# A quantized linear layer: all rounding passes of a group on VectorE in one linked run, GpSimd with the roots alone

### What is the reference?

```python
def _mx_quantize(t, eps=1e-30):
    rows, K = t.shape
    blocks = t.reshape(rows, K // BLOCK_SIZE, BLOCK_SIZE)
    scales = jnp.maximum(jnp.max(jnp.abs(blocks), axis=-1) / FP6_E2M3_MAX, eps)
    q = _nearest_on_grid(blocks / scales[..., None], _GRID)
    return (q, scales)
...
xq, xs = _mx_quantize(x2)
wq, ws = _mx_quantize(w2)
xd = (xq * xs[..., None]).reshape(x2.shape)
wd = (wq * ws[..., None]).reshape(w2.shape)
out = xd @ wd.T + bias
```

### What was edited?

The five passes that GpSimd made for each group are issued on VectorE, in the order of the computation, each linked to the one before by a semaphore. A group is rounded to its end before the next is normalised; the moments of the group after next and the addition of the group before stand between two groups. GpSimd makes the roots. There are two buffers instead of three.

```diff
--- before.py
+++ after.py
@@ -1333,69 +1333,54 @@
 
     NBL = D // MX_BLOCK
     norm = Norm(nc, ctx, "ql_norm", G, r, buffers=2)
-    acts = [Fp6(sb, f"act{p}", G * NBL) for p in range(3)]
+    acts = [Fp6(sb, f"act{p}", G * NBL) for p in range(2)]
     tokens = [f.x[:, :, :].rearrange("p (g b) w -> p g (b w)", g=G) for f in acts]
     wd = r.fp6_weight.x[:, :, :].rearrange("p b w -> p (b w)")
     xdT, wdT = sb("xdT", [D, G, T]), sb("wdT", [D, D])
-    order_s, pool_order_s = sem("dve_order"), sem("pool_order")
+    order_s = sem("dve_order")
     wdT_psum, wdT_ready = sem("wdT_psum"), sem("wdT_ready")
-    scales_ready, divided, rounded, off_ready, middles_found = sem("scales_ready"), sem("divided"), sem("rounded"), sem("off_ready"), sem("middles_found")
+    normalised = sem("normalised")
     xd_ready, xdT_psum, xdT_ready, y_psum, x_done = sem("xd_ready"), sem("xdT_psum"), sem("xdT_ready"), sem("y_psum"), sem("x_done")
     b_wd, b_xdT, b_y = r.bank[0:3]
-    STEPS = range(-2, NG + 1)
-
-    def group(n):
-        return 0 <= n < NG
-
     class Quantized(Following):
         def gpsimd(self, pool):
-            g_ = nc.gpsimd
-            order = Chain(g_, pool_order_s)
-            for t in STEPS:
-                n = t + 1
-                if group(n):
-                    pool.wait_ge(scales_ready, n + 1)
-                    acts[n % 3].divide(g_).then_inc(divided, 1)
-                n = t
-                if group(n):
-                    pool.wait_ge(rounded, n + 1)
-                    acts[n % 3].take_off(g_).then_inc(off_ready, 1)
-                if group(t + 2):
-                    norm.take_rstd(pool, t % 2, t + 2)
-                if group(n):
-                    pool.wait_ge(middles_found, n + 1)
-                    acts[n % 3].lower(g_, order.link).then_inc(xd_ready, 1)
+            for n in range(NG):
+                norm.take_rstd(pool, n % 2, n)
 
         def vector(self, dve):
             v = nc.vector
             order = Chain(nc.vector, order_s, sem("settled"))
-            for t in STEPS:
-                n = t + 1
-                if group(n):
-
-                    dve.wait_ge(norm.rstd_ready, n + 1)
-                    after(dve, xdT_psum, n - 2)
-                    order.link(norm.apply(n % 2, [tokens[n % 3][:, k, :] for k in range(G)], [r.x[:, n * G + k, :] for k in range(G)]))
-                    acts[n % 3].take_scales(v, order.link).then_inc(scales_ready, 1)
-                n = t
-                if group(n):
-                    dve.wait_ge(divided, n + 1)
-                    acts[n % 3].round(v, order.link).then_inc(rounded, 1)
-                n = t + 2
-                if group(n):
-
-                    after(dve, scales_ready, n - 1)
-                    x_final(dve, n * G + G - 1)
-                    norm.take_moments(order, n % 2, [r.x[:, n * G + k, :] for k in range(G)])
-                n = t
-                if group(n):
-                    dve.wait_ge(off_ready, n + 1)
-                    acts[n % 3].find_middles(v).then_inc(middles_found, 1)
-                n = t - 1
-                if group(n):
-                    dve.wait_ge(y_psum, n + 1)
-                    four = slice(n * G, n * G + G)
-                    v.tensor_tensor(r.x[:, four, :], r.x[:, four, :], b_y[:, :].rearrange("p (g d) -> p g d", g=G), ALU.add).then_inc(x_done, 1)
+            link = order.link
+
+            def moments(n):
+                after(dve, normalised, n - 1)
+                x_final(dve, n * G + G - 1)
+                norm.take_moments(order, n % 2, [r.x[:, n * G + k, :] for k in range(G)])
+
+            def add_x(n):
+                dve.wait_ge(y_psum, n + 1)
+                four = slice(n * G, n * G + G)
+                v.tensor_tensor(r.x[:, four, :], r.x[:, four, :], b_y[:, :].rearrange("p (g d) -> p g d", g=G), ALU.add).then_inc(x_done, 1)
+
+            moments(0)
+            moments(1)
+            for n in range(NG):
+                act = acts[n % 2]
+                dve.wait_ge(norm.rstd_ready, n + 1)
+                after(dve, xdT_psum, n - 1)
+                norm.apply(n % 2, [tokens[n % 2][:, k, :] for k in range(G)], [r.x[:, n * G + k, :] for k in range(G)]).then_inc(normalised, 1)
+                dve.wait_ge(normalised, n + 1)
+                link(act.take_scales(v, link))
+                link(act.divide(v))
+                link(act.round(v, link))
+                link(act.take_off(v))
+                link(act.find_middles(v))
+                act.lower(v, link).then_inc(xd_ready, 1)
+                if n + 2 < NG:
+                    moments(n + 2)
+                if n > 0:
+                    add_x(n - 1)
+            add_x(NG - 1)
             dve.wait_ge(x_done, NG)
 
         def scalar(self, act):
@@ -1417,7 +1402,7 @@
 
                 pe.wait_ge(xd_ready, n + 1)
                 for k in range(G):
-                    last = m.transpose(b_xdT[:, T * k:T * k + T], tokens[n % 3][:, k, :], r.ident[:, :])
+                    last = m.transpose(b_xdT[:, T * k:T * k + T], tokens[n % 2][:, k, :], r.ident[:, :])
                 last.then_inc(xdT_psum, 1)
                 pe.wait_ge(xdT_ready, n + 1)
                 after(pe, x_done, n)
```

### What did one profiled run look like?

How to read it: one execution, slowest core, us unless ns; L and a number is a source line. 1 busy time by engine, 2 the same in 40 slices (tenths; PEclk the granted TensorE clock), 3 DMA queues, 4 the chain that set the end, 5 groups by cost and what they waited for, 6 DMA issues and landing times. The chain is left out here.

```text
span 768.7 us, 16021 instructions
## 1 busy us (share of the span) xinstructions
PE 554.2 (72%) x5295; PEld 454.9 (59%) x5296; DVE 497.3 (65%) x1306; ACT 357.6 (47%) x908; POOL 411.2 (53%) x516
## 2 busy tenths in 40 slices
PE   1683599976999932669998420999837899982596
PEld 1572498855677721446777310788735577772596
DVE  5763755667998688389887650455546898876132
ACT  2141165525787710157777100555403588850263
POOL 4421333336886456568755474365615777547144
PEclk9895599988999965589999655999969699995698
DMA  3387000019990000398000011222130000003231
GB/s 101 84 247 225 0 2 0 0 41 166 167 157 4 2 1 0 87 229 180 2 2 2 26 49 59 60 75 75 44 109 1 1 3 15 15 17 104 69 100 41
DMA packets 58023, 49.22 MB, mean 64 GB/s; under 512 B 5256, under 2 KB 52046, under 8 KB 57947
## 3 DMA queue, kind: packets, MB, share of 16 engines
q1 hardware_dynamic: 53790, 40.86, 24.7%
q0 software_dynamic: 3872, 7.40, 2.9%
q10 hardware_dynamic: 288, 0.02, 0.0%
HBM read 20.19 MB, written 28.13 MB: 63 GB/s over the span
## 5 line engine op out<-in xcount | busy, mean ns | idle before, releaser
L821 POOL TENSOR_TENSOR at_exps<-at_exps,at_rtotal 128x1232 f32<-128x1232 f32 x48 | 107.9, 2248 | 68.9 <-DVE at_rtotal L879 68.5
L899 ACT ACTIVATE at_pT<-banks 77x512 f32<-77x512 f32 x192 | 103.6, 589 | 30.5 <-PE banks L956 30.5
L956 PE MATMUL banks<-ident,at_exps 128*77 128x128 f32 x768 | 108.2, 286 | 6.8 <-ACT at_pT L899 3.9
L956 PEld LDWEIGHTS banks<-ident,at_exps 128*77 128x77 f32 x768 | 87.7, 152 | 33.4 <-issue 25.7
L865 DVE TENSOR_REDUCE at_mx<-banks 128x16 f32<-128x1232 f32 x48 | 68.7, 1430 | 29.0 <-PE banks L1029 28.8
L871 DVE TENSOR_TENSOR at_exps<-banks,at_mx 128x616 f32<-128x616 f32 x96 | 72.2, 793 | 1.6
L878 DVE TENSOR_REDUCE at_total<-at_exps 128x16 f32<-128x1232 f32 x48 | 68.4, 1425 | 2.6 <-ACT at_exps L936 2.6
L1521 POOL DMA_INDIRECT gf_y_rows<-gf_y,gf_target x46 | 45.3, 985 | 40.9 <-DVE gf_y L1638 27.9
L936 ACT ACTIVATE at_exps<-at_exps 128x616 f32<-128x616 f32 x96 | 64.2, 718 | 4.5 <-DVE at_exps L871 4.5
L963 PE MATMUL banks<-at_pT,at_v_wide 77*32 77x128 f32 x1536 | 62.7, 282 | 0.0
L1026 PE MATMUL banks<-at_k_wide,at_qT 32*128 32x308 f32 x384 | 41.0, 497 | 21.5 <-DVE at_exps L871 15.6
(11 more groups left out here) (393 smaller groups left out, 1350.6 us busy)
## 6 DMA issues: line engine op xcount, KB each, us to landing
gf_scratch<-blank SPq DMA_DIRECT2D x19, 520.0 KB, 13.3
sf_scratch<-blank SPq DMA_DIRECT2D x9, 1028.0 KB, 19.1
gf_rows<-gf_scratch SPq DMA_DIRECT2D x23, 130.0 KB, 2.2
sf_rows<-sf_scratch SPq DMA_DIRECT2D x19, 128.5 KB, 2.0
raw_L_W<-in_L_ffn_W SPq DMA_DIRECT2D x1, 2048.0 KB, 11.1
L_W<-in_L_ffn_W SPq DMA_DIRECT2D x2, 1024.0 KB, 8.0
at_exps<-gf_y_rows SPq DMA_DIRECT2D x4, 512.0 KB, 6.0
L_We<-in_L_ffn_We SPq DMA_DIRECT2D x1, 1024.0 KB, 6.8
```

Source lines behind the costliest of these rows:

```text
L821: p_.tensor_tensor(e[:, :, :], e[:, :, :], spread(rtotal[n % 2][:, :], 2, S), ALU.mult).then_inc(probs_ready, 1)
L899: s.activation(pT[:, Q4 * k:Q4 * k + Q4, :], b_pT[k % 2][0:S, :], ACT.Copy).then_inc(pT_ready, 1)
L956: last = m_.transpose(b_pT[k % 2][0:S, T * i:T * i + T], exps[n % EB][:, Q4 * k + i, :], r.ident[:, :])
```

### How long did it take before?

| | |
|---|---|
| median of 3 runs | 768.48 us (767.82 to 774.82) |
| the profiled execution | 770.33 us, span 768.7 us |
| busy: PE, PEld, DVE, ACT, POOL | 554.2, 454.9, 497.3, 357.6, 411.2 us |
| the stage of the quantized linear layer | 266.5 to 317.5 us |

### What happened to the run time?

New time over old: 0.9941, so faster.

| | before | after |
|---|---|---|
| median, both timed together, 20 runs each | 770.1 us | 765.41 us |
| ratio, 95% interval | | 0.9941 (0.9924 to 0.9958) |
| span of the profiled execution | 768.7 us | 763.8 us |
| the stage, first normalise to end of last addition | 51.00 us | 44.65 us |
| busy in the stage: DVE, POOL | 36.37, 28.43 us | 38.96, 3.57 us |

The ratio is 4.5 us of 770.1 (3.2 to 5.9). It is faster, by less than 1%. The 768.48 us of the kernel before that the forecast started from was the median of three runs; timed together with the changed kernel it is 770.1.

What follows compares the result with a forecast made beforehand. Dependences between VectorE and GpSimd, not either engine's work, were taken to fill the 51.0 us stage. Groups 35.5, moments 2.7, additions 1.4 and tail 4.9 gave 44.5, saving 6.5, less 1 for the root: 763.0 us, range 760.0 to 766.3.

Steps and rivals of the forecast that it cites:

- The sum for the stage: First normalise to last addition to x: 35.5 + 2.7 + 1.4 + 4.9 = 44.5 us instead of 51.0, saving 6.5.
- four groups of 8.9 us: In the stage: each group's passes from normalise to last three, all on VectorE, take 8.9 us; 35.5 for four.
- two moments: Between groups: the moments of groups 2 and 3 stand on VectorE, 1.35 us each.
- two additions: Between groups: two of the additions to x stand on VectorE, 0.7 us each.
- tail of 4.9: From the end of the last rounding pass to the end of the last addition, 4.9 us stay.
- mask and step: In each group on VectorE: 0.78 us together, the step alone estimated at 0.36, as the mask takes.
- The step from the stage to the kernel: Behind the stage: what follows starts earlier by the gain; TensorE's clock can move the rest by a microsecond or two.
- The term for the root: Next group's root beside the normalise may hold VectorE up, up to 1 us in three groups; 1 us taken off.
- The way to the other side: Each of 11 linked passes a group costs some 0.4 us more, 17.6 in all, overlap not repaid; near 780 us.

### Why was the prediction right?

**The outcome in one line.** With all passes on VectorE the stage falls from 51.00 to 44.65 us, because GpSimd's long passes no longer hold VectorE's passes up (a normalise from 4.00 us to 1.11, in two groups, and others by less), and because no hand-over keeps VectorE waiting between groups. The main cause is the hold-up by GpSimd, about 10 us of VectorE's time before. In the changed kernel, passes put back on GpSimd for which nobody waits lengthened the stage by 7.75 us, all of it in three normalises (from 1.1 to 3.96, 3.39 and 3.68 us), and the kernel by 8.4 us (median against median); at 52.40 us that stage is longer than the 51.00 before the change. Where the three last passes alone went to VectorE, the stage gained 5.13 us of the 6.35, with the normalises at 1.11. With the divide and the subtraction alone there, the two long normalises stayed at 4.00 and the stage grew by 0.85 us.

**The sum for the stage was right.** It was laid out as four groups of 8.9 us, two moments, two additions and a tail of 4.9, in all 44.5 us; 44.65 were measured. The terms held to within a few tenths, and what they missed cancelled: a group took 9.06 us from the start of its normalise to the end of its last pass (296.41 to 305.47 for the last), 0.7 more over four groups, of which mask and step account for most (0.43 us each where 0.36 had been put down); the moments and additions between groups took 3.5 us where 4.1 had been; the tail took 4.90 (305.47 to 310.37). Each moved pass took 0.69 us. One reading was slightly off and is not in the sum: GpSimd's three last passes took 3.7 us with their gaps in the kernel before, and 3.6 was stated.

**How more work takes less time.** Twenty passes of 0.69 us add 13.8 us to VectorE. They are paid for by hold-ups that go (2.9 in each of two normalises, 0.7 in each of three steps, and 0.7 to 0.9 in each of three passes of the last group, 10.3 us) and by the second group's moments, 1.2 us, which now run ahead of the stage while VectorE waits for the first root. That leaves VectorE 2.3 us more busy by these rounded terms, and 2.6 were measured. The stage is shorter all the same, because VectorE's idle time falls from 14.6 to 5.7 us; 2.85 of these 8.9 are in the wait ahead of the last addition (6.47 us, now 3.62), as the last group's three last passes no longer run on GpSimd while VectorE is idle. An engine that looks 71% busy in a stage can take more work and be done sooner, when part of its busy time is hold-up.

**The Trainium skill on this point.** "SBUF — State Buffer", section "SBUF: two separate sides", says that VectorE and GpSimd have one pair of ports in common, that the one that starts first holds it for its whole length while the other blocks, and that on VectorE's side this concerns instructions in a two-port mode, or with two inputs in SBUF against a GpSimd instruction that reads SBUF. The traces agree for GpSimd's passes of 128x512: the four pieces of a normalise take 1.11 us together alone and 4.00 beside three such passes, and a rounding with two inputs in SBUF 1.42 instead of 0.69. VectorE's reduction (0.69 us from 304.96 in the kernel with passes put back, beside the last of them), its moments (0.86), and its addition with one input in PSUM (0.68 us from 301.44 in the kernel before, beside a GpSimd pass from 301.60) were not lengthened. The traces do not agree for the root, as the next paragraph shows.

**One term was wrong.** I took off 1 us because the next group's root, now beside a normalise, might hold it up as the long passes do. It did not: the root of 1.02 us from 286.70 stood beside a normalise of 1.11 us from 286.83, and the other roots of the stage (1.01 us from 265.93 and from 276.45) beside normalises of 1.11 and 1.08. That term measured 0.

**The step from the stage to the kernel hid an error of the other sign.** The prediction let everything behind the stage start earlier by the stage's gain, and left a microsecond or two to TensorE's clock without a term for it. It forecast a gain of 5.5 us; the stage gained 6.35, the kernel 4.5 (3.2 to 5.9). The term for the root, 1 us too pessimistic, stood in for about half of that loss, by accident. Of the 2.4 us between the forecast 763.0 and the measured 765.41, 1.6 lie in the kernel before: it took 770.1 us when both were timed together, and the forecast had started from 768.48.

In the changed kernel TensorE's granted clock was 0.50 and 0.91 in the first two stretches of 5 us of the next attention, against 0.58 and 1.00 before, and about 0.8 us of the lead was lost by its first scores. From the end of the stage to the last tile of that attention 93.21 us passed at a mean clock of 0.91, against 91.84 at 0.93 before: 1.37 of the 1.8 us. With matmuls that nobody reads keeping the clock at 1.00 through the stage, the kernel before took 771.43 us and the changed one 763.18, 8.25 apart with stages 5.84 apart, and the same attention took 93.82 us at 0.89 in the first and 91.46 at 0.94 in the second. So where the differences outside the stage arise is largely found, and they go with the clock; that the clock is all of it is not shown, nor why it comes out lower in one kernel than in the next. One kernel stays unexplained: with the three last passes alone on VectorE the stage gained 5.13 us and the next attention took 91.84 as before, yet the kernel gained only 2.2 us (0.8 to 3.6). The two others that differ from the one before in this stage alone ended 2.7 and 3.2 us later than their stages say (stages +0.85 and +1.40 us, kernels +3.5 and +4.6), of which 1.4 and 1.1 lie in that attention.

**The way to the other side** was that linked passes on VectorE cost 0.4 us more each than the rows showed. They took 0.69 us with 0.03 to 0.04 between them, as in the trace of the kernel before.

### What carries over to other kernels?

Before splitting a chain of passes between VectorE and GpSimd, compare the length of each VectorE instruction with and without a GpSimd pass beside it: a normalise of nearly four times its length here hid in VectorE's busy share, and removing GpSimd's passes paid for twenty more passes on VectorE. Judge such a split pass by pass, since the half that ran beside the normalise brought 5.13 us of 6.35 and the other half alone made the stage longer. And read a change to one stage in that stage first: the time of the kernel carried 1.8 to 3.2 us from elsewhere, as much as half of this effect.

### What did the runs show of the hardware that was not expected?

- GpSimd's root (power, 128x4, 1.02 us by the profile) did not hold a normalise beside it (1.11 us, as alone), while its passes of 128x512 (1.05 to 1.26 us) did. The other way round the small instructions grew beside VectorE's passes with two inputs in SBUF, not beside a normalise (0.21 and 1.01 us): with VectorE's last passes beside it, the root took 1.46 us, and with the middles pass beside it the addition of epsilon (0.20 us alone) took 0.74.
- A GpSimd subtraction of 128x512 took 1.26 us with two different input tiles and 1.01 us (5.03 for five) where both inputs were the same tile. No run here tells why.
- Keeping TensorE busy through the stage held the granted clock at 1.00 and shortened the tail behind the last pass (in the changed kernel four transposes 0.60 us instead of 1.11, eight matmuls with their bias 1.3 instead of 2.3), but the clock fell in the next attention all the same, to 0.66 or 0.50 over a stretch of 5 us.
